# LoRA-A products of two-adapter groups in the spare channels of the short block; outputs, x1 and the expert table's rows on GpSimd's queue

## The diff under test

The short block of 96 channels becomes block 0 instead of block 10, and the weight tables get 32 more columns there, in which `tails` puts the A rows of the next group's two adapters (16 each, for gate and up). In a pair group the A-products come out of block 0's base matmuls (`base`) in rows 96 to 127, and the 16 matmuls of `lora_a` are gone; other groups keep theirs. LoRA-B of a pair group uses 96 rows with a stacked `t_x` and a `b_x` that VectorE makes with a per-row sign. TensorE's order at the group boundary changes: the base matmuls of the next group's blocks 0 and 1 stand between the last `down` steps, and their LoRA-B products after them. What ScalarE and VectorE read from the down banks (`keep_lp`, `keep_sums`) moves behind block 0 of the next group, and the `post` steps move to other blocks. Stores of the outputs, loads of x1 (but the first) and of the expert table's rows (`b2`) are issued by GpSimd instead of SyncE, in the order store, b2, x1; the A-down loads are halved into two parts with semaphores of their own.

```diff
-FW = [min(P, F - P * f) for f in range(FB)]
+FW = [F - P * (FB - 1)] + [P] * (FB - 1)
+FO = [sum(FW[:f]) for f in range(FB + 1)]
+FX = FB * P
+TAIL = 2 * R
+assert FW[0] + TAIL == P
...
+PE_POST, ACT_POST, DVE_POST = {2: 0, 3: 1, 5: 4, 6: 5}, {2: 0, 4: 3, 5: 4}, {4: 2, 5: 4, 7: 6}
...
+            return (table[:, c, 0:FW[0]], slice(0, FW[0])), (table[:, c, P:FX], slice(FW[0], F))
+
+        def tails(tables, agu):
+
+            rows = agu[:, :, :].rearrange("p b (c q r) -> p q c b r", c=KC, q=2)
+            return [(t[:, :, FW[0]:P].rearrange("p c (s r) -> p c s r", s=2), rows[:, q, :, 4:6, :]) for q, t in enumerate(tables)]
...
+            with sp.Fori(2, NG - 1) as it:
+                load_group(it, False)
...
-            def lora_a(g):
-                pe.wait_ge(xt_hi_ready, 2 * (g + 1))
-                pe.wait_ge(xt_lo_ready, 2 * (g + 1))
-                pe.wait_ge(agu_mixed, g + 1)
-                pe.wait_ge(agu_lo_ready, g + 1)
-                by_kind(g, lora_a_of)
-
-            def lora_a_of(pair):
-                for q in range(2):
-                    dst = m_bank[0][:, q * GT:(q + 1) * GT]
-                    for c in range(KC):
-                        lhs = [x[:, c * 2 + q, :, :].rearrange("p b r -> p (b r)") for x in (agu_hi, agu_lo)]
-                        if pair:
-                            pe.matmul(dst, lhs[0], xt_hi[:, c, :], start=(c == 0), stop=False)
-                            last = pe.matmul(dst, lhs[0], xt_lo[:, c, :], start=False, stop=(c == KC - 1))
...
-            def gate_up(g, f, first):
-                w, cols = FW[f], slice(f * P, f * P + FW[f])
-                dst = gu_bank[f % 2]
...
+            def base(g, f, first):
+
+                n, cols = g * FB + f, slice(f * P, (f + 1) * P)
+                wait(pe, mul_done, n - 1)
+                if f == 0:
+                    if first:
+                        pe.wait_ge(stage_hi, ST_W)
+                        pe.wait_ge(stage_lo, ST_W)
+                    pe.wait_ge(xt_hi_ready, 2 * (g + 1))
+                    pe.wait_ge(xt_lo_ready, 2 * (g + 1))
+                    pe.wait_ge(tail_hi_ready, g + 1)
+                    pe.wait_ge(tail_lo_ready, g + 1)
+                dst = gu_bank[(g + f) % 2]
+                terms = [(w, c, k, m, q) for q, w in enumerate(((wg_hi, wg_lo), (wu_hi, wu_lo))) for c in range(KC)
+                         for k, m in ((0, 0), (0, 1), (1, 0))]
+
+                def term(at):
+                    w, c, k, m, q = terms[at]
+                    return pe.matmul(dst[:, q * GT:(q + 1) * GT], w[k][:, c, cols], (xt_hi, xt_lo)[m][:, c, :],
+                                     start=(at == 0), stop=False, skip_group_check=True)
+
+                for at in range(len(terms) - 1):
+                    term(at)
+                if f > 0:
+                    term(-1)
+                    return
+
+                def last_and_lora_a(pair):
+                    last = term(-1)
+                    if not pair:
+                        for q in range(2):
+                            for c in range(KC):
+                                lhs = [x[:, c * 2 + q, :, :].rearrange("p b r -> p (b r)") for x in (agu_hi, agu_lo)]
+                                last = three(m_bank[0][:, q * GT:(q + 1) * GT], lhs, (xt_hi[:, c, :], xt_lo[:, c, :]), c == 0, c == KC - 1)
+                    last.then_inc(lora_a_done, 1)
+
+                by_kind(g, last_and_lora_a)
+
+            def lora_b(g, f):
+                dst, k = gu_bank[(g + f) % 2], (g + f) % 2
                 pe.wait_ge(b_hi_ready, g * FB + f + 1)
-                pe.wait_ge(b_lo_ready, g * FB + f + 1)
...
+                pe.wait_ge(b_x_ready, g * FB + f + 1)
...
-                    pe.wait_ge(t_mix_ready, g + 1)
+                    pe.wait_ge(t_rows_ready, g + 1)
                     pe.wait_ge(t_lo_ready, g + 1)
 
-                def lora_b(pair):
-                    k = f % 2
-                    terms = ((b_mix[k], t_mix),) if pair else ((b_hi[k], t_hi), (b_hi[k], t_lo), (b_lo[k], t_hi))
+                def add(pair):
+                    terms = ((b_x[k], t_x),) if pair else ((b_hi[k], t_hi), (b_hi[k], t_x), (b_x[k], t_hi))
+                    rows = 3 * TAIL if pair else P
                     for q in range(2):
                         for n, (b, t) in enumerate(terms):
-                            last = pe.matmul(parts[q], b[:, q, 0:w], t[:, q, :], start=False,
+                            last = pe.matmul(dst[0:FW[f], q * GT:(q + 1) * GT], b[0:rows, q, 0:FW[f]], t[0:rows, q, :], start=False,
                                              stop=(q == 1 and n == len(terms) - 1), skip_group_check=True)
                     last.then_inc(gu_done, 1)
 
-                by_kind(g, lora_b)
+                by_kind(g, add)
...
             transpose_x1(0, 0, 0)
-            lora_a(0)
+            base(0, 0, True)
+            base(0, 1, True)
+            lora_b(0, 0)
+            lora_b(0, 1)
 
 
             for g in range(NG):
                 first, last = g == 0, g == NG - 1
-                for f in range(FB):
-                    gate_up(g, f, first)
-                    if not first:
-                        post(g - 1, f)
-                    if f >= 2:
-                        if f == FB - 1 and not last:
-                            transpose_x1(g + 1, (g + 1) % 2, (g + 1) // 2)
-                        down(g, f - 2, first)
+                for f in range(2, FB):
+                    base(g, f, first)
+                    lora_b(g, f)
+                    if not first and f in PE_POST:
+                        post(g - 1, PE_POST[f])
+                    if f == FB - 1 and not last:
+                        transpose_x1(g + 1, (g + 1) % 2, (g + 1) // 2)
+                    down(g, f - 2, first)
                 down(g, FB - 2, first, [0])
                 if not last:
-                    lora_a(g + 1)
+                    base(g + 1, 0, False)
                 down(g, FB - 2, first, [1])
+                if not last:
+                    base(g + 1, 1, False)
+                    lora_b(g + 1, 0)
                 down(g, FB - 1, first)
+                if not last:
+                    lora_b(g + 1, 1)
...
+            act_pair = act.alloc_register("act_pair")
+
             def split_agu(g):
+                act.reg_load(act_pair, is_pair[0:1, bass.ds(g, 1)])
+                with act.If_eq(act_pair, 0):
+                    act.wait_ge(agu_loaded, 16 * GB * (g + 1))
+                    wait(act, lora_a_done, g)
+                    copy(agu_hi[:, :, :, :], agu[:, :, :].rearrange("p b (q r) -> p q b r", r=R))
                 act.wait_ge(agu_loaded, 16 * GB * (g + 1))
                 wait(act, lora_a_done, g)
-                copy(agu_hi[:, :, :, :], agu[:, :, :].rearrange("p b (q r) -> p q b r", r=R)).then_inc(agu_hi_ready, 1)
-
...
-                    copy(agu_hi[:, :, 4:6, :], agu_lo[:, :, 4:6, :].bitcast(F32)).then_inc(agu_mixed, 1)
+                for dst, rows in tails((wg_hi, wu_hi), agu):
+                    last = copy(dst, rows)
+                last.then_inc(tail_hi_ready, 1)
+
+            def split_t(g):
+                act.reg_load(act_pair, is_pair[0:1, bass.ds(g, 1)])
+                with act.If_ne(act_pair, 0):
+                    act.wait_ge(t_f_ready, g + 1)
+                    copy(t_hi[FW[0]:P, :, :], t_f[FW[0]:P, :, :]).then_inc(t_hi_ready, 1)
+                    copy(t_x[0:TAIL, :, :], t_f[FW[0]:P, :, :])
+                    copy(t_x[TAIL:2 * TAIL, :, :], t_f[FW[0]:P, :, :]).then_inc(t_rows_ready, 1)
...
-            def split_t(g):
-                act.wait_ge(t_f_ready, g + 1)
-                copy(t_hi[:, :, :], t_f[:, :, :]).then_inc(t_hi_ready, 1)
-                copy(t_mix[0:32, :, :], t_f[0:32, :, :])
-                copy(t_mix[64:P, :, :], t_f[64:P, :, :]).then_inc(t_mix_ready, 1)
-
-            def split_b(g, f):
-                h = int(f >= FH[0])
...
-                copy(b_mix[f % 2][0:96, :, 0:FW[f]], bst[h][0:96, :, c0:c0 + FW[f]])
-                copy(b_hi[f % 2][:, :, 0:FW[f]], bst[h][:, :, c0:c0 + FW[f]]).then_inc(b_hi_ready, 1)
+                c0 = FO[f] - FO[h * FH[0]]
+                copy(b_hi[k][:, :, 0:FW[f]], bst[h][:, :, c0:c0 + FW[f]]).then_inc(b_hi_ready, 1)
...
+            def keep_lp(g):
+                act.wait_ge(down_done, g * FB + FB)
+                for u in range(2):
+                    c0 = DR * (1 - u)
+                    copy(lp[:, u, :], bank[2 * u][:, c0:c0 + LP]).then_inc(lp_copied, 1)
...
+                    elif f == 0:
+                        keep_lp(g - 1)
+                    if not first and f in ACT_POST:
+                        post(g - 1, ACT_POST[f])
...
+            dve_pair = dve.alloc_register("dve_pair")
+
             def split_agu(g):
-                dve.wait_ge(agu_hi_ready, g + 1)
-                lo(agu_lo[:, :, :, :], agu[:, :, :].rearrange("p b (q r) -> p q b r", r=R), agu_hi[:, :, :, :]).then_inc(agu_lo_ready, 1)
```

(201 more changed lines are left out.)

170 lines of the change are left out of this document (67 added, 103 removed).

## The computation

```python
def lora_add(base, inp, A, B):
    Ab = A[layer_idx][lora_indices]
    Bb = B[layer_idx][lora_indices]
    t = jnp.einsum('bri,bni->bnr', Ab, inp)
    return base + jnp.einsum('bor,bnr->bno', Bb, t) * SCALE
gate = lora_add(jnp.einsum('bnh,fh->bnf', x, W_gate), x, A_gate, B_gate)
up = lora_add(jnp.einsum('bnh,fh->bnf', x, W_up), x, A_up, B_up)
act = jax.nn.silu(gate) * up
down = lora_add(jnp.einsum('bnf,hf->bnh', act, W_down), act, A_down, B_down)
...
base_out = jnp.einsum('bsi,oi->bso', x, W) + b
gates = jax.nn.softmax(jnp.einsum('bsi,ei->bse', x, Wr), axis=-1)
proj_r = jnp.einsum('bsi,eri->bser', x, A)
lora_out = jnp.einsum('bser,eor->bseo', proj_r, Bm)
lora_mix = jnp.einsum('bse,bseo->bso', gates * SCALE, lora_out)
return base_out + lora_mix
```

## The kernel as it stood

| | us |
|---|---|
| median of 3 runs | 1174.69 (1174.11 to 1176.7) |
| profiled execution, its own time | 1178.09 |
| its span | 1176.3 |
| TensorE busy | 1132.7 (96%) |
| VectorE busy | 618.1 (53%) |
| ScalarE busy | 504.0 (43%) |
| one group, 700.1 to 758.0 us: TensorE busy | 57.9 of 57.9, granted clock 1.00 |
| the same: VectorE, ScalarE busy | 31.1, 27.0 |

### One profiled run, no edit

The page is one execution under the profiler, slowest core; times in us unless marked ns, Lnnn a source line. Parts: engine busy times, 40 slices in busy tenths (PEclk is TensorE's granted clock), DMA queues, the critical chain, the costliest instruction groups (busy, mean ns, idle before and its releaser), DMA issues.

```text
span 1176.3 us, 26667 instructions
## 1 busy us (share of the span) xinstructions
PE 1132.7 (96%) x8252; PEld 1075.6 (91%) x8253; DVE 618.1 (53%) x1671; ACT 504.0 (43%) x1398; POOL 4.6 (0%) x12
## 2 busy tenths in 40 slices
PE   6999899589999999999999999999999999999997
PEld 6788778479999999999999999999999999999996
DVE  5365554546646464645454546455555555454542
ACT  4233322344535353535353535444444444444442
POOL 0000000000000000000000000000000000000000
PEclk9899999899999999999999999999999999999998
DMA  8432686442322222222223231313131313131310
GB/s 284 165 109 71 206 273 194 133 126 84 80 73 67 73 66 74 66 74 66 75 64 83 57 91 52 92 50 92 50 94 49 93 49 95 51 97 47 92 29 19
DMA packets 100170, 108.96 MB, mean 93 GB/s; under 512 B 18320, under 2 KB 71312, under 8 KB 99130
## 3 DMA queue, kind: packets, MB, share of 16 engines
q1 hardware_dynamic: 91946, 88.60, 26.8%
q10 hardware_dynamic: 6928, 12.76, 2.9%
q0 software_dynamic: 1152, 5.64, 1.6%
HBM read 86.04 MB, written 20.88 MB: 91 GB/s over the span
## 4 chain that ended last, share of the span: by engine, by line
PE 87%; SPq 5%; DMA 4%; issue 2%; DVE 1%; ACT 1%; DVEq 0%; ACTq 0%
PE bank L740 41%; PE bank L783 23%; PE bank L573 4%; PE bank L575 4%; PE bank L574 4%; PE bank L754 3%; DMA x_sorted<-x1o 3%; PE bank L813 3%; DMA bdn<-in_b_down 1%; PE bank L722 1%; PE bank L721 1%; PE bank L696 1%; SPq L381 1%; PE bank L802 1%; SPq L371 1%
## 5 line engine op out<-in xcount | busy, mean ns | idle before, releaser
L1046 ACT ACTIVATE sg<-bank 128x256 f32<-128x256 f32 (+1 forms) x176 | 67.6, 384 | 370.1 <-PE bank L754 369.9
L1427 DVE TENSOR_TENSOR sg<-sg,bank 128x256 f32<-128x256 f32 (+1 forms) x176 | 73.9, 420 | 273.4 <-ACT sg L1046 273.4
L740 PE MATMUL bank<-xt_hi,wg_hi 128*128 128x256 f32 (+1 forms) x704 | 201.1, 286 | 0.0
L740 PE MATMUL bank<-xt_lo,wu_hi 128*128 128x256 f32 (+1 forms) x704 | 198.9, 282 | 0.0
L740 PE MATMUL bank<-xt_lo,wg_hi 128*128 128x256 f32 (+1 forms) x704 | 198.7, 282 | 0.0
L740 PE MATMUL bank<-xt_hi,wg_lo 128*128 128x256 f32 (+1 forms) x704 | 198.0, 281 | 0.0
L740 PE MATMUL bank<-xt_hi,wu_hi 128*128 128x256 f32 (+1 forms) x704 | 197.7, 281 | 0.0
L740 PE MATMUL bank<-xt_hi,wu_lo 128*128 128x256 f32 (+1 forms) x704 | 197.6, 281 | 0.0
L783 PE MATMUL bank<-w_hi,act_hi 128*128 128x274 f32 (+1 forms) x704 | 161.1, 310 | 0.4 <-ACT act_hi L845 0.4
L783 PE MATMUL bank<-w_lo,act_hi 128*128 128x274 f32 (+1 forms) x704 | 152.5, 298 | 0.0
L783 PE MATMUL bank<-w_hi,act_lo 128*128 128x274 f32 (+1 forms) x704 | 151.9, 297 | 0.0
(11 more groups left out here) (208 smaller groups left out, 1837.4 us busy)
## 6 DMA issues: line engine op xcount, KB each, us to landing
bst<-in_b_gu SPq DMA_DIRECT2D x128, 96.0 KB, 3.0
ad<-in_a_down SPq DMA_DIRECT2D x128, 88.0 KB, 2.0
bst<-in_b_gu SPq DMA_DIRECT2D x128, 76.0 KB, 2.6
xs<-in_x SPq DMA_DIRECT2D x136, 64.0 KB, 2.1
x_sorted<-x1o ACTq DMA_DIRECT2D x34, 256.0 KB, 2.3
agu<-in_a_gu SPq DMA_DIRECT2D x128, 64.0 KB, 1.8
xo<-x_sorted SPq DMA_DIRECT2D x128, 64.0 KB, 1.8
out<-xo SPq DMA_DIRECT2D x124, 64.0 KB, 1.6
```

The costliest lines, as they stand in the source:

```text
L740: pe.matmul(part, weights[k][:, c, cols], (xt_hi, xt_lo)[m][:, c, :], start=(c == 0 and n == 0 and part is parts[0]), stop=False, skip_gro ...
L1046: act.activation(sg[f % 2][0:FW[f], :], gu_bank[f % 2][0:FW[f], 0:GT], ACT.Silu).then_inc(silu_done, 1)
L1427: dve.tensor_tensor(s, s, gu_bank[f % 2][0:FW[f], GT:2 * GT], ALU.mult).then_inc(mul_done, 1)
```

## Measured

Change in run time: +0.18%.

The changed kernel takes 1177.2 us (median of 20 runs, 1173.88 to 1180.4) against 1175.28 us of the kernel before (20 runs): ratio 1.0018, 95% interval 1.0009 to 1.0026. It is 2 us slower, where 30 us less were forecast.

What follows compares the result with a forecast made beforehand. TensorE was taken to bound the group loop, busy for all 57.9 us of the sampled group. Removed matmuls, 16 x 1.90 = 30 us, with the queue holding or costing a fraction, gave 1174.7 - 30 = about 1145 us, range 1138 to 1166.

Steps and rivals of the forecast that it cites:

- the removed matmuls: TensorE's stream, group loop: dropping sixteen separate LoRA-A matmuls of 0.119 us saves 1.90 us a group, 30 us over 16 groups.
- the sum of the queue's chain: GpSimd's queue after the outputs: 24 transfers at 0.6 us plus about 2 us of landing, 16.4 us, just inside about 18.
- The first groups: First group: A-product waits for fewer splits, perhaps 2 us gained; extra small splits of the weights cost about 1 us.
- VectorE's sums: Sums out of the down banks, 2 us, move between block 0's and 1's products; block 2's factors about 0.2 us ahead.
- The strongest way to the other side: GpSimd's small transfers cost 1 us each, x1 lands 8 us late in 14 groups, kernel 1257 us; chance of slower 0.13.
- The rival that the new order or the later outputs are to blame: Rival in the SyncE follow-up: not the queue, so pause or loss stays, 1170 us or more; no chance given.

## Afterwards

### Why the gain of the removed matmuls did not show

**Main cause.** The forecast was that 24 transfers a group on GpSimd would just fit between "outputs ready" and the transposes that need x1. They do not: the chain takes 19.2 us and TensorE is there after 17.45 us, so TensorE pauses 1.6 us in each of 14 groups (22.7 us of waits in all), which swallows the removed work; the group takes 58.07 us against 57.44. With the eight x1 loads in front of the eight loads of expert rows, and nothing else changed, the pause is gone, the group takes 56.08 us and the kernel 1149.97 us (ratio to before 0.9778, 0.9748 to 0.9808). With eight more transfers for the same bytes on that queue the pause grew by 4.8 us.

Two parts of the change meet in this pause. In the kernel before, TensorE came to the transposes 22.08 us after the outputs, and with only the three kinds of transfers moved to GpSimd, in the same order, it does not wait. With the outputs a block later the 22.08 us became 17.45, less than the 19.2 of the chain.

**The step that failed: the sum of the queue's chain.** It put 24 issues at 0.6 us and 2 us of landing, 16.4 us, against 18 us available. The issues are 0.58 to 0.59 us apart, and with a gap of 0.38 us before the last of each eight the three batches come to 14.7 us (4.88, 4.94 and 4.89), near the 14.4 of the sum. Left out were the gaps between the three batches, 1.19 and 1.03 us (740.73 less 739.54, 746.70 less 745.67), where the registers with the next eight indices are loaded and no wait is open, and the 0.7 us from the outputs to the first store; the way from the last issue to TensorE was 1.5 us and not 2. The time available was 17.45 us and not 18. A period of 57.44 us, in place of the 57.9 of a window chosen by eye, takes off 0.5 us, and the outputs take off 0.4: they were ready at 733.71 us before, and a block of 4.7 us later is 738.4 and not 738. Terms of 0.3 to 1.2 us decided it, because the margin was 1.6 us of 18 and the same gap recurs in every group. The Trainium skill, DMA: Bandwidth & Descriptors, section "Anatomy of one DMA — SWDGE (gpsimd) path", gives about 2.0 us of fixed time for one such transfer; the trace agrees, with a median of 2.0 us from issue to landing for the x1 loads.

**The order in the queue counts more than its load.** GpSimd is 16% busy, yet it closes the loop, since its 24 transfers all start on one event, the outputs, and the ones that TensorE needs next come last. The expert rows are needed only three blocks into the next group. The Trainium skill, DMA: Bandwidth & Descriptors, section "Issuing engines are not separate DMA queues", says of spreading transfers over engines that it saves only issuing time, "which is usually small relative to the DMA itself". For one transfer the trace agrees, 0.50 us of issuing against 2.0 us until it lands. For 24 in one queue it does not: the landings overlap and the issuing adds up, to 14.7 of the 19.2 us.

**The removed matmuls: the mechanism right, the size too large.** Sixteen matmuls of 0.119 us, 1.90 us a group, left TensorE's stream. Without the pause the group fell by 57.44 - 56.08 = 1.4 us, and between the kernel before with only the move to GpSimd (1168.46 us) and the changed kernel with x1 in front (1149.97 us) lie 18.5 us, where 30 were forecast for the removed matmuls. Added up over two groups from the starts in the timelines, from the kernel before to the one with x1 in front, the distances behind the `down` matmuls rose from 36.75 to 37.14 us, those behind LoRA-B from 5.38 to 5.55, those behind the first transposes of the later steps from 0.26 to 0.55, those behind the base matmuls from 63.08 to 63.22: 0.5 us a group given back. Which part of the new order causes it was not tried.

**The first groups: right in sign by luck.** A gain of 2 us less 1 us of splits was expected in the first group. The first two groups together took 118.99 us against 122.83, 3.8 us less. The kernel before with only the move to GpSimd took 115.98 us there and 1168.46 us in all (ratio 0.9937, 0.9917 to 0.9958). So the move to GpSimd, forecast as a risk alone, is worth 7 us by itself at the start, where SyncE's queue is full. The gain forecast from the A-products does not show: the first group takes 59.48 us in the changed kernel with x1 in front and 58.55 us in the kernel before with only the move, 0.9 us less. That the first transposes come 3.0 us earlier than before (227.93 against 230.92 us) stays open: in the profiled executions of the other kernels of this study they start between 227.9 and 229.3 us, at 228.52 in the kernel before with only the move, and the profiled execution of the kernel before was 2.8 us above its median.

**VectorE's sums: no cost, as forecast.** They were put at 2 us and 0.2 us ahead of TensorE's need of block 2's factors. They take 2.0 us (707.34 to 709.33 us), and the factors are ready 0.3 to 0.7 us before the product that reads them. With x1 in front TensorE has no wait at all from 300 to 1110 us. One group of the changed kernel, VectorE and TensorE:

```profile
707.34 0.28 DVE L1472 TENSOR_TENSOR mask_down<-key_down,key_token 128x128 f32 x1
...
708.93 0.40 DVE L1492 TENSOR_TENSOR xo<-xo,bank 128x242 f32<-128x242 f32 x1
709.25 0.48 DVE L1419 SCALAR_TENSOR_TENSOR b_x<-b_hi,b_sign,bst 128x256 fp32r<-128x256 f32 x1
```

```profile
710.33 0.40 PE L761 MATMUL bank<-t_x,b_x 96*128 96x256 f32 x2
```

**The strongest way to the other side: right in place, wrong in size.** It was the late x1, at 1 us a transfer and 8 us a group. The transfers cost 0.585 us, and 2.0 us a group were lost (58.07 against 56.08 us with x1 in front), the pause and what the clock took in one group.

**The rival that the new order or the later outputs are to blame.** With the three kinds of transfers back on SyncE and the rest of the change kept, TensorE does not wait for x1 either, so the outputs' later block is not enough for a pause. That kernel took 1166.39 us (0.9921, 0.9898 to 0.9945), not 1150. About half of the difference is in the first group, 66.83 us against 59.48, where ScalarE waits 11.4 us for a weight stage that SyncE loads; the other half is in the later groups, where LoRA-B's factors queue behind x1 on SyncE and ScalarE waits 1.94 us for them. The fastest kernel of this study has GpSimd's queue with x1 in front.

### What to carry to other kernels

When transfers move to another queue, write down the whole chain from the event that releases the first to the landing of the one that the bottleneck waits for, with the register loads between batches and the delay before the first, and set it against the time that the bottleneck will then need. A step moved later shortens that time: here the outputs, one block later, took it from 22.08 to 17.45 us. Put what is needed first at the front of the queue; here that swap of two lines is the difference between 1177 and 1150 us. Take the period of a loop from two starts of the same instruction, not from windows chosen by eye.

### What the runs showed of the hardware

A GpSimd transfer of 64 KB in 32 rows keeps GpSimd for 0.50 us, and the next one starts 0.58 to 0.59 us after it; one of 688 KB in the kernel before keeps it for 0.53 us (0.66 for the first). So the issue costs nearly the same for both sizes, and cutting a load in two for the same bytes costs a full issue (4.8 us for eight).

Of the 14 pauses in the changed kernel, 1.6 us on average, 13 left the granted clock at 1.00; one, of 1.72 us, was followed by 3.4 us at 0.50, the lower level, and its group took 59.34 us instead of the 58.07 us of the mean. With pauses of 6.45 us the clock fell in every group and was 0.50 for some 4 us behind the pause, which cost another 2 us a group.
